# One row maximum of sixteen per attention round taken from a half sum and a half difference of scores

### What is the reference?

```python
# x (2, 1024, 256), 32 query heads (4 x 8), 8 key heads, head size 8; float32
scores = jnp.einsum('bsqhd,bthd->bqhst', qh, kh) * scale      # 1024 queries x 1024 keys
probs = jax.nn.softmax(scores, axis=-1)
a_dot = jnp.einsum('bqhst,bthd->bsqhd', probs, vh)
sigma_q = jax.nn.elu(q)
a_mem = sigma_q @ memory / (sigma_q @ memory_norm)
x = layernorm(x + a_dot * (1 - w) + a_mem * w)                # w = sigmoid(memory_weight)
x = layernorm(x + ternary_ffn(x))                             # silu(up) * gate, down
```

### What does the change do?

Pair p = 2 of every round from round 2 on is made in another way. The keys of the first head of each group of four (`j = 0`) are copied once into `ksd`, which holds both key halves times 0.5 (k = 0) and the first half times 0.5 with the second half times -0.5 (k = 1). One product over all 112 rows then gives the half sum of the scores of key t and key t + 512, another the half difference; the larger of the two scores is the half sum plus the absolute value of the half difference. TensorE writes the half difference to bank 1 at the end of tb = 4 of the round two before, ScalarE takes its absolute value into SBUF behind exponential 18, TensorE writes the half sum to bank 0 at tb = 5, and VectorE adds the two and takes the maximum in one instruction over 512 elements. Since that instruction doesn't negate, the maxima of head 0 keep their sign and the constant rows of its keys are negative. Rows that were never written must now be finite, so GpSimd zeroes them in `qop` first.

```diff
--- before.py
+++ after.py
@@ -59,6 +59,10 @@
 JOBS = (2, 0, 1)
 ER = DE // P
 CONSTS = 5
+OPS = 6
+AIDED, AIDED_FROM = 2, 2
+LOWEST = -3.0e38
+MINUS_ONE_PAIR = -(1.0 + 0x00BC00 / 2 ** 23) * 2.0 ** -7
 ONE_PAIR = (1.0 + 0x003C00 / 2 ** 23) * 2.0 ** -7
 EXP_BITS = 0x7F800000
 K_TOP = 13
@@ -86,6 +90,10 @@
         identf = sb("identf", [P, P])
         identb = sb("identb", [P, P], BF16)
         ones = sb("ones", [P, P])
+        ksd = sb("ksd", [GROUP + MAX_ROW, BATCH, 2, NH // HG, HALF], FP16)
+        fold = sb("fold", [P, 4])
+        adif = sb("adif", [P, HALF])
+        both = sb("both", [P, HALF])
         mx = sb("mx", [P, 2, PAIRS])
         mrest = sb("mrest", [P, PAIRS])
         mpc = sb("mpc", [P, 2, P], BF16)
@@ -181,6 +189,10 @@
 
             return TILES * q + 2 * HG * (t // (2 * HG)) + HG * (t % 2) + head_of(t) + 1
 
+        def is_aided(q, p):
+
+            return q >= AIDED_FROM and p == AIDED
+
         def rows_of(half, n):
 
             return slice(GROUP * half, GROUP * half + n)
@@ -207,6 +219,8 @@
         qop_in = [sem(f"qop_in{c}") for c in range(4)]
         mrow_in = [sem(f"mrow_in{c}") for c in range(4)]
         score_a, max_done = sem("score_a"), sem("max_done")
+        fold_ready, ksd_done, qop_clear = sem("fold_ready"), sem("ksd_done"), sem("qop_clear")
+        dif_ready, adif_done = sem("dif_ready"), sem("adif_done")
         split_step, mt_ready, mt_copied = sem("split_step"), sem("mt_ready"), sem("mt_copied")
         score_b, prob_done, pv_done = sem("score_b"), sem("prob_done"), sem("pv_done")
         acc_saved, sel_ready, rden_done, sel_used = sem("acc_saved"), sem("sel_ready"), sem("rden_done"), sem("sel_used")
@@ -282,6 +296,8 @@
 
                 b, hg = c // 2, c % 2
                 src = qd[b, i].rearrange("a (d h) s -> (a d) (h s)", d=DH)[:, HG * HALF * hg:HG * HALF * (hg + 1)]
+                if is_first(i, c):
+                    sp.wait_ge(qop_clear, 1)
                 for half in range(2):
                     sp.dma_start(qop[rows_of(half, MAX_ROW), c, :, :].rearrange("r h s -> r (h s)"),
                                  src.unsqueeze(0).broadcast_to([KPIECES, SPAN, HG * HALF])).then_inc(qop_in[c], 16)
@@ -296,7 +312,7 @@
             def load_kop(b, hs):
 
                 sp.wait_ge(pc_out[2], 16 * (2 * b + hs + 1))
-                sp.wait_ge(ops_set, 4 * (b + 1))
+                sp.wait_ge(ops_set, OPS * (b + 1))
                 for r in range(KPIECES):
                     src = kd[b, hs, r].rearrange("(d h) s -> d (h s)", d=DH)
                     rows = slice(GROUP * hs + SPAN * r, GROUP * hs + SPAN * (r + 1))
@@ -366,13 +382,17 @@
 
                 pool.memset(vop[:, b, :, :, DH:DH + 1], 1.0).then_inc(ops_set, 1)
                 pool.memset(vop[:, b, :, :, DH + 1:VW], 0.0).then_inc(ops_set, 1)
-                pool.wait_ge(ops_set, 4 * b + 2)
+                pool.wait_ge(ops_set, OPS * b + 2)
                 for half in range(2):
-                    pool.memset(kop[GROUP * half + 32:GROUP * (half + 1), b, :, :].rearrange("r h s -> r (h s)").bitcast(F32),
-                                ONE_PAIR).then_inc(ops_set, 1)
-                pool.wait_ge(ops_set, 4 * (b + 1))
+                    tail = kop[GROUP * half + 32:GROUP * (half + 1), b, :, :].rearrange("r (g j) s -> r g j s", g=NH // HG).bitcast(F32)
+                    pool.memset(tail[:, :, 1:HG, :], ONE_PAIR).then_inc(ops_set, 1)
+                    pool.wait_ge(ops_set, OPS * b + 3 + 2 * half)
+                    pool.memset(tail[:, :, 0, :], MINUS_ONE_PAIR).then_inc(ops_set, 1)
+                pool.wait_ge(ops_set, OPS * (b + 1))
 
             pool.wait_ge(const_ready, CONSTS)
+            pool.memset(qop[32:GROUP, :, :, :].rearrange("r c h s -> r (c h s)").bitcast(F32), 0.0).then_inc(qop_clear, 1)
+            pool.wait_ge(qop_clear, 1)
             set_operands(0)
             set_operands(1)
 
@@ -525,6 +545,13 @@
                         act.wait_ge(gate_ready, ER * (g - 1))
                     nc.scalar.activation(zp[:, g % 2, 0, kc, :], ps[:, zbank(g, kc), :], ACT.Copy, scale=ZTOP).then_inc(zhi_done, 1)
 
+            def size_difference(q):
+
+                act.wait_ge(dif_ready, q - AIDED_FROM + 1)
+                if q > AIDED_FROM:
+                    act.wait_ge(max_done, PAIRS * (q - 1) + AIDED + 1)
+                nc.scalar.activation(adif[:, :], ps[:, 1, :], ACT.Abs).then_inc(adif_done, 1)
+
             def save_acc(i, c):
 
                 q = 4 * i + c
@@ -544,6 +571,8 @@
                         act.wait_ge(pv_done, times_v_done(q - 1, t + PSLOTS))
                     nc.scalar.activation(prob[:, t % PSLOTS, :], ps[:, 4 + slot_of(t) % 3, :], ACT.Exp,
                                          scale=SCALE).then_inc(prob_done, 1)
+                    if t == TILES // 2 + 2 and exists(i, c, 2):
+                        size_difference(q + 2)
                     if t == 2 * HG and not first:
                         save_acc(*at(i, c, -1))
                     if t == MISC_SLOT and is_last(i) and c == 3:
@@ -665,8 +694,13 @@
                     dve.wait_ge(score_a, PAIRS * q + p + 1)
                     if p == 0 and not (isinstance(i, int) and q < 2):
                         dve.wait_ge(split_step, 4 * (q - 1))
-                    v.tensor_reduce(mx[:, c % 2, p:p + 1], ps[:, 2 * (p % 2):2 * (p % 2) + 2, :],
-                                    AX.XY, ALU.max, negate=True).then_inc(max_done, 1)
+                    if is_aided(q, p):
+                        dve.wait_ge(adif_done, q - AIDED_FROM + 1)
+                        v.tensor_tensor_reduce(both[:, :], ps[:, 0, :], adif[:, :], 1.0, LOWEST,
+                                               ALU.add, ALU.max, mx[:, c % 2, p:p + 1]).then_inc(max_done, 1)
+                    else:
+                        v.tensor_reduce(mx[:, c % 2, p:p + 1], ps[:, 2 * (p % 2):2 * (p % 2) + 2, :],
+                                        AX.XY, ALU.max, negate=p >= TPC).then_inc(max_done, 1)
 
             def early_max(k):
 
@@ -805,6 +839,24 @@
                 norm_apply(CHUNKS + g + (sts.start > 0), xr[:, tiles, :], yout[:, b, :, :], yout_done, range(sts.start, sts.stop))
 
 
+            def fold_signs():
+
+                dve.wait_ge(ident_ready, 2)
+                v.tensor_reduce(fold[:, 2:3], identf[:, 0:MAX_ROW], AX.X, ALU.add).then_inc(fold_ready, 1)
+                v.tensor_reduce(fold[:, 3:4], identf[:, GROUP:P], AX.X, ALU.add).then_inc(fold_ready, 1)
+                dve.wait_ge(fold_ready, 2)
+                v.tensor_scalar(fold[:, 0:1], fold[:, 2:3], fold[:, 3:4], 0.5, ALU.add, ALU.mult).then_inc(fold_ready, 1)
+                v.tensor_scalar(fold[:, 1:2], fold[:, 2:3], fold[:, 3:4], 0.5, ALU.subtract, ALU.mult).then_inc(fold_ready, 1)
+
+            def fold_keys(b):
+
+                dve.wait_ge(kop_in[b], 64)
+                dve.wait_ge(fold_ready, 4)
+                for k in range(2):
+                    v.tensor_scalar(ksd[:, b, k, :, :], kop[0:GROUP + MAX_ROW, b, 0:NH:HG, :],
+                                    fold[0:GROUP + MAX_ROW, k:k + 1], None, ALU.mult).then_inc(ksd_done, 1)
+
+            fold_signs()
             scale_keys(0)
             for j in JOBS:
                 take_rest(0, j)
@@ -841,6 +893,8 @@
             early_max(22)
             elu(3)
             early_max(23)
+            fold_keys(0)
+            fold_keys(1)
             for st in range(TPC):
                 scale_mem(3, st)
                 if st == 0:
@@ -975,6 +1029,10 @@
                             pe.wait_ge(kop_in[b], 64)
                     if not (is_first(i, c) and p < 2):
                         pe.wait_ge(max_done, PAIRS * q + p - 1)
+                    if is_aided(q, p):
+                        pe.matmul(ps[:, 0, :], qop[0:GROUP + MAX_ROW, c, j, P * st:P * (st + 1)],
+                                  ksd[:, b, 0, hg, :], start=True, stop=True).then_inc(score_a, 1)
+                        continue
                     for half in range(2):
                         rows = rows_of(half, MAX_ROW)
                         last = pe.matmul(ps[:, 2 * (p % 2) + half, :], qop[rows, c, j, P * st:P * (st + 1)],
@@ -985,6 +1043,15 @@
 
                 max_scores(0, k // PAIRS, [k % PAIRS])
 
+            def difference(i, c):
+
+                q, b, hg, j, st = 4 * i + c, c // 2, c % 2, AIDED // TPC, AIDED % TPC
+                if q < AIDED_FROM + 2:
+                    pe.wait_ge(ksd_done, 2 * (b + 1))
+                pe.wait_ge(max_done, PAIRS * q + AIDED - 1)
+                pe.matmul(ps[:, 1, :], qop[0:GROUP + MAX_ROW, c, j, P * st:P * (st + 1)],
+                          ksd[:, b, 1, hg, :], start=True, stop=True).then_inc(dif_ready, 1)
+
             def turn_max(i, c, bank=MISC):
 
                 q = 4 * i + c
@@ -1004,7 +1071,7 @@
                 rows, key = rows_of(t % 2, ROWS), P * (key_tile(t) % (TB // 2))
                 if t == 0:
```

(4 more changed lines are left out.)

### Where does the old version spend its time?

How to read it: one execution, slowest core, us unless ns; L and a number is a source line. 1 busy time by engine, 2 the same in 40 slices (tenths; PEclk the granted TensorE clock), 3 DMA queues, 4 the chain that set the end, 5 groups by cost and what they waited for, 6 DMA issues and landing times. The chain is left out here.

```text
span 839.5 us, 18177 instructions
## 1 busy us (share of the span) xinstructions
PE 754.9 (90%) x7116; PEld 253.6 (30%) x7116; DVE 718.6 (86%) x873; ACT 649.6 (77%) x1189; POOL 150.5 (18%) x222
## 2 busy tenths in 40 slices
PE   5457899999999999999999999999999999989996
PEld 3223432222222222222222222222222223345554
DVE  3457789999999999999999999999999997765556
ACT  3403459999999899989999999999999998864442
POOL 5311226340000000000000000000000250034443
PEclk9757769999999999999999999999999999999998
DMA  5422330201000000000000000000000000000001
GB/s 177 132 75 75 87 103 23 71 22 72 23 26 25 26 25 22 21 22 22 22 21 22 23 24 26 24 26 24 21 22 22 23 2 3 2 0 1 27 26 50
DMA packets 16893, 30.68 MB, mean 37 GB/s; under 512 B 4456, under 2 KB 12520, under 8 KB 16104
## 3 DMA queue, kind: packets, MB, share of 16 engines
q1 hardware_dynamic: 15688, 23.24, 8.4%
q10 hardware_dynamic: 1120, 6.29, 2.3%
HBM read 22.97 MB, written 5.77 MB: 34 GB/s over the span
## 5 line engine op out<-in xcount | busy, mean ns | idle before, releaser
L668 DVE TENSOR_REDUCE mx<-ps 128x1 f32<-128x1024 f32 x512 | 586.8, 1218 | 35.3 <-PE ps L980 35.2
L545 ACT ACTIVATE prob<-ps 128x512 f32<-128x512 f32 x1024 | 557.6, 595 | 61.4 <-PE ps L1014 50.0
L1028 PE MATMUL ps<-prob,vop 128*32 128x256 f32 x4096 | 327.9, 392 | 29.7 <-ACT acc_sb L534 29.7
L980 PE MATMUL ps<-kop,qop 48*128 48x512 f16 x1024 | 305.1, 392 | 14.0 <-DMA kop<-k_pieces 12.7
L1014 PE MATMUL ps<-qop,kop 51*128 51x512 bf16 x1024 | 311.9, 386 | 1.4 <-DVE wscale L852 0.8
L1028 PEld LDWEIGHTS ps<-prob,vop 128*32 128x32 f32 x4096 | 81.2, 108 | 234.3 <-issue 108.6
L1014 PEld LDWEIGHTS ps<-qop,kop 51*128 51x128 f16 x1024 | 61.5, 94 | 214.2 <-ACT prob L545 184.4
L393 POOL TENSOR_TENSOR mpc<-mx,zeros 128x16 bf16<-128x16 f32 x32 | 7.0, 220 | 517.1 <-DVE mx L668 517.1
L1137 PE MATMUL ps<-qop,upT 128*128 128x512 f16 x256 | 57.4, 379 | 6.6 <-DVE rest L784 6.4
L980 PEld LDWEIGHTS ps<-kop,qop 48*128 48x128 bf16 x1024 | 53.2, 94 | 25.8 <-issue 19.8
L445 POOL TENSOR_TENSOR prob<-rest,prob 128x512 f16<-128x512 f32 x32 | 37.0, 1167 | 44.5 <-ACT prob L564 44.5
(11 more groups left out here) (101 smaller groups left out, 387.0 us busy)
## 6 DMA issues: line engine op xcount, KB each, us to landing
qop<-q_pieces SPq DMA_DIRECT2D x64, 192.0 KB
q_pieces<-pcs SPq DMA_DIRECT2D x16, 192.0 KB, 3.3
fraw<-in_L_ffn_W_up ACTq DMA_DIRECT2D x2, 1024.0 KB, 8.0
xr<-in_L_attn_x SPq DMA_DIRECT2D x4, 512.0 KB, 7.6
fraw<-in_L_ffn_W_gate ACTq DMA_DIRECT2D x2, 1024.0 KB, 4.8
fraw<-in_L_ffn_W_down ACTq DMA_DIRECT2D x2, 1024.0 KB, 7.6
kop<-k_pieces SPq DMA_DIRECT2D x8, 192.0 KB
out<-kop SPq DMA_DIRECT2D x3, 512.0 KB, 2.9
```

Source lines behind the costliest of these rows:

```text
L545: nc.scalar.activation(prob[:, t % PSLOTS, :], ps[:, 4 + slot_of(t) % 3, :], ACT.Exp, scale=SCALE).then_inc(prob_done, 1)
L668: v.tensor_reduce(mx[:, c % 2, p:p + 1], ps[:, 2 * (p % 2):2 * (p % 2) + 2, :], AX.XY, ALU.max, negate=True).then_inc(max_done, 1)
L980: last = pe.matmul(ps[:, 2 * (p % 2) + half, :], qop[rows, c, j, P * st:P * (st + 1)], kop[rows, b, HG * hg + j, :], start=True, stop=True)
L1028: last = pe.matmul(ps[VW * j:VW * (j + 1), ACC, cols], vop[:, b, key_tile(t), HG * hg + j, :], prob[:, t % PSLOTS, cols], start=(group == ...
```

### What were the times without the change?

| quantity | value |
|---|---|
| time, median of three runs | 841.94 us |
| time of the profiled execution | 841.34 us |
| its span | 839.5 us |
| TensorE busy | 754.9 us (90%) |
| VectorE busy | 718.6 us (86%) |
| ScalarE busy | 649.6 us (77%) |
| VectorE, maxima of L668 | 512, 1,218 ns each |
| VectorE, 512 elements from PSUM and SBUF (L784) | 32, 748 ns each |
| ScalarE, exponentials of L545 | 1,024, 595 ns each |
| ScalarE, accumulator copy of L534 | 32, 592 ns each |
| TensorE, first pass of L980 | 1,024, 392 ns each |

### Faster or slower?

New time over old: 1.0415, so slower.

The changed kernel takes 877.77 us, the median of six runs (875.66 to 878.21), against 842.67 us (841.27 to 843.99) for the kernel before in as many runs. The ratio is 1.0415, 95% interval 1.040 to 1.0429: 35.1 us slower.

A forecast was written before the change was run, and what follows sets the result against it. The prediction took ScalarE and TensorE, pacing each other in the attention rounds, to bound the kernel, with VectorE following. It added 16 us for the rounds and 3 us for the start to 841.9 us: 861 us, range 852 to 868.

The forecast's parts named there:

- VectorE follows, so shortening a maximum buys nothing: Attention rounds: ScalarE and TensorE pace each other, so cutting one maximum from 1.15 to about 0.75 us gains nothing by itself.
- The rival: Attention rounds: VectorE, 96% busy, is the real limit; 0.4 us saved thirty times, about 833 us; faster by over 0.2%: 0.12.
- 0.3 us of new stall plus 0.22 us of streaming at the transposes: Half difference ahead of the transposes: TensorE waits for pair 0's readout, then streams 512 columns; about 0.5 us a round.
- ScalarE's absolute value fills a hole: ScalarE in each round: the 0.56 to 0.6 us pass mostly fits a 0.65 us idle time that TensorE's delay keeps open.
- Thirty rounds x 0.53 us: Attention rounds: the added time per round, not made up later, over thirty rounds; 16 us in all.
- 3 us of start: Before the rounds: four folded key arrays on VectorE, 2 to 4 us, and perhaps 1 us waiting for the second batch's keys.

### Why was the prediction right in direction and too low in size?

The forecast was 861 us, 852 to 868; the kernel took 877.8. It had the direction and about half of the reason: it left the cost of the half sum out of its sum, and its price for the start was too small.

**The main cause.** The change made the rounds that write a half difference 0.89 us longer each on TensorE, 25.8 of the 34.3 us by which the profiled execution grew, and delayed the start of the rounds by 8.4 us. Of the 0.89 us, 0.42 is the half sum, a product over all 112 rows that starts 0.32 us behind the score product ahead of it and 0.33 us ahead of the next, where two products of 48 rows had run beside those scores: with the half sum over 48 rows (the second key half's share left out), everything else alike, the kernel took 866.9 instead of 877.8 us, and its rounds shrank by 0.40 us. Another 0.25 is TensorE waiting for VectorE to read pair 0 of the maxima out of the bank that the half difference overwrites: with the half difference behind the transposes the kernel took 869.9 us. The last 0.22 is the half difference's own product. With these three costs taken out at once (the half sum over 48 rows, the half difference behind the transposes, the second batch element's key copies in the first round) the kernel took 847.3 us against 843.5 us before.

**"VectorE follows, so shortening a maximum buys nothing": right.** The kernel before, with that maximum over half the scores (680 instead of 1,218 ns), took 842.5 us against 842.4, and the distance between its first and last accumulator copies stayed 601.2 us. The rival, that VectorE at 96% busy is the limit, is refuted. A busy share of 96% (144.7 of the 150 us from 300 to 450 us) beside a single idle time of 0.63 us once per round was enough slack.

**"0.3 us of new stall plus 0.22 us of streaming at the transposes": right in kind, and 0.05 us a round too much.** Measured 0.47 us, from 1.50 to 1.97 us between the score products on either side of the transposes: 0.25 us for the stall, 0.22 us for the product.

**"ScalarE's absolute value fills a hole": right.** Left out in all rounds but one, the kernel took 877.1 us, and ScalarE's idle time ahead of the exponential whose score follows the transposes grew from 0.24 to 1.12 us.

**"Thirty rounds x 0.53 us": this step failed.** The sum had only the half difference; the half sum was taken as an even trade, one product in place of two. But the two had run side by side, one in rows 0 to 47 and one in rows 64 to 111, each beside a score product in the other half: in the kernel before, scores 20 and 21 start 0.23 us apart with both products of the pair between them. With the half sum between them they start 0.65 us apart, 0.32 and 0.33 us for each step. The trace of the kernel before had shown this: four products of about 0.38 us each began within 0.25 us. The term left out is 29 x 0.42 = 12.2 us. An estimate from these rows: 0.22 of the 0.42 us is the half sum's own streaming, what the half difference costs between a score and the 112-row transposes, and about 0.1 us comes with each of the two changes of height, from 51 to 112 rows and back.

The Trainium skill states in "TensorE: Matmul & The Clock Gate", section "Part 3: Packing small matmuls — row/col tiling", that a weight load overlaps products in flight only when the row groups differ. The traces don't bear this out. The half sum's 112-row weights began to load 0.32 us behind the start of the score product ahead of them, but its 48-row weights 0.01 us behind it, though rows 0 to 47 lie within the 51 rows of that score. And the transposes' 112-row weights began to load at 415.69 us, 0.07 us behind the start of the 112-row half difference in the same rows. "TensorEngine Tiling (Array Packing)", section "Key Properties", says that a change of tiling mode drains the engine. That fits all three, as the one load that waited is the one where the height changes from 51 to 112 rows. The 48-row half sum changed its height and left the other rows free at once, so the rule is the better fit and not shown.

**"3 us of start": mis-sized, it measured 8.4 us.** The work, scaled copies of the keys, was 1.75 us for four arrays where 2 to 4 were said. The wait for the second batch element's keys was taken as perhaps 1 us and was 7.18 us: the last two of their loads were issued from 102.2 to 103.7 us and VectorE went on at 113.7 us, with the rows that TensorE needed behind it in its order. With the second batch element's copies made in the first round instead, the kernel took 870.1 us and the rounds started at 109.4 instead of 118.1 us.

Together, by the two profiled executions, which lie 34.3 us apart where 19 were forecast: 12.2 us of the half sum and 5.5 us up to the first copy left out, less 2.4 us too much at the transposes (16 where 29 x 0.47 = 13.6 were measured), make the missing 15.3 us. The other 1.5 us between 861 and 877.8 us are the medians, 35.1 us apart, and the kernel before, whose median rose from 841.9 to 842.7 us with three more runs.

### What carries over to other kernels?

Ask which products run side by side before you merge them: one tall product in place of two short ones in different row groups halves the number of instructions and lengthens the stretch, here by 0.4 us each time. A busy share near 100% doesn't make an engine the limit; look for its idle time in each round, and try the relief alone before paying for it elsewhere. New setup work that needs late data goes to where its result is first used, not in front of what releases the main loop: an engine works in order, and everything behind the wait waits too.

### What was not expected of the hardware?

- A product over 112 rows keeps neighbours of 51 rows 0.32 to 0.33 us away from start to start, where short products in the two row halves follow at 0.23 us with two more beside them. The 112-row transposes follow it at 0.23 us.
- Weights load while a product in the same rows is in flight: 0.07 us behind the start of a 112-row product for 112-row weights, 0.01 us behind the start of a 51-row product for 48-row weights.
- VectorE's add-and-maximum over 512 elements from PSUM and SBUF takes 691 ns, and 83 ns more for a separate instruction that reads its result out; a plain maximum over 512 elements from PSUM took 680 ns. Halving the elements saved 44% of the 1,218 ns, not half.
- Scaling 1,024 16-bit elements per partition in SBUF took 480 ns on VectorE, as long as 512 elements of 32 bits (0.94 us for two).
- The loads of the second batch's keys, four of 192 KB in two pairs, were usable only 10 us after the last of them was issued, at a time when ScalarE's 1,024 KB load for the next stage was under way as well. How much of the 10 us is due to that load wasn't tried.
